# Attention: the two heads of a pair on different halves of TensorE's rows, pieces for the row maxima in couples around six averaging blocks

## The edit

Each head of a pair gets its own half of the rows: head 0's channels lie on rows 0 to 63 and head 1's on rows 64 to 127 of the operands. A piece is a product over 64 rows instead of 96. A chunk still uses all 128 rows: in the half of the other head the queries' operand holds zeros and the keys' operand ones, and the row that carries the maximum is row 96 for head 0 and row 32 for head 1. The loads of Q and K are one transfer for each head and part, 16 a pair instead of 8, and the row of maxima is two transfers instead of one. The pieces have one fixed order for all pairs: the same piece of head 0 and of head 1 directly behind one another (a couple). In every third step TensorE makes one couple, then an averaging block, then a second couple; there are six averaging blocks (four of two rounds, two of one).

```diff
-def load_head_rows(eng, p, dst, which, part, hl, qkt_dram, loaded):
-    rows = hl * 2 * DM + which * DM + (p % PAIRS) * 2 * HD
-    eng.dma_start(dst[part * HD:(part + 1) * HD].bitcast(FP32),
-                  qkt_dram[rows:rows + 2 * HD, bass.ts(p // PAIRS, SEQ)].rearrange("(h d) t -> d h t", h=2)).then_inc(loaded, 16)
+def rows_of(head):
+    return slice(head * H, (head + 1) * H)
+
+
+def load_head_rows(eng, p, dst, which, part, head, hl, qkt_dram, loaded):
+    rows = hl * 2 * DM + which * DM + ((p % PAIRS) * 2 + head) * HD
+    eng.dma_start(dst[head * H + part * HD:head * H + (part + 1) * HD, head].bitcast(FP32),
+                  qkt_dram[rows:rows + HD, bass.ts(p // PAIRS, SEQ)]).then_inc(loaded, 16)
 
 
 def load_heads(eng, p, q, k, qkt_dram, loaded):
     for part in range(4):
-        load_head_rows(eng, p, q, 0, part, part % 2, qkt_dram, loaded)
-        load_head_rows(eng, p, k, 1, part, part // 2, qkt_dram, loaded)
+        for head in range(2):
+            load_head_rows(eng, p, q, 0, part, head, part % 2, qkt_dram, loaded)
+            load_head_rows(eng, p, k, 1, part, head, part // 2, qkt_dram, loaded)
...
-    MAX_ROW = 96
+    MAX_ROW = (96, 32)
...
-    units = [[u for i in range(NC) for u in ((0, NC - 1 - i), (1, i))], [u for i in range(NC) for u in ((0, i), (1, NC - 1 - i))]]
+    couples = [(6, 0), (2, 0), (5, 0), (6, 1), (4, 0), (5, 1), (7, 0), (4, 1), (3, 0), (1, 0), (7, 1), (0, 0)]
     row_pieces = []
-    for each in units:
-        mine = []
-        for a, b in zip(each[0::2], each[1::2]):
-            (wh, wq), (nh, nq) = (a, b) if a[1] >= HALF else (b, a)
-            mine += [(wh, wq, 0, STC), (nh, nq, 0, (nq + 1) * P), (wh, wq, STC, (wq + 1) * P - STC)]
-        row_pieces.append(mine)
-    NP = len(row_pieces[0])
+    for qc, later_part in couples:
+        for head in range(2):
+            keys = (qc + 1) * P
+            row_pieces.append((head, qc, STC, keys - STC) if later_part else (head, qc, 0, min(keys, STC)))
+    NP = len(row_pieces)
+    piece_at = {(head, qc, k0): x for x, (head, qc, k0, _) in enumerate(row_pieces)}
...
-    upto = [(i + 1) * NP // NX for i in range(NX)]
-    avg_at = {1: (0, 1), 5: (2, 3), 9: (4, 5), 12: (6, 7), 16: (8, 9)}
+    avg_at = {1: (0, 1), 4: (2, 3), 7: (4, 5), 10: (6, 7), 13: (8,), 16: (9,)}
...
-                sp.dma_start(qs[s][MAX_ROW:MAX_ROW + 1].bitcast(FP32).rearrange("o h (c q) -> o (h c) q", c=NC),
-                             neg_max[:, p % 2, :].bitcast(FP32)).then_inc(row_loaded[s], 16)
+                for head in range(2):
+                    sp.dma_start(qs[s][MAX_ROW[head]:MAX_ROW[head] + 1, head].bitcast(FP32).rearrange("o (c q) -> o c q", c=NC),
+                                 neg_max[head * NC:(head + 1) * NC, p % 2, :].bitcast(FP32)).then_inc(row_loaded[s], 16)
...
-                nc.gpsimd.memset(qs[p][KS:P].bitcast(FP32), 0.0).then_inc(rows_filled, 1)
+                for head in range(2):
+                    nc.gpsimd.memset(qs[p][rows_of(1 - head), head].bitcast(FP32), 0.0).then_inc(rows_filled, 1)
...
-                nc.tensor.matmul(bank_of(p, x)[:, 0:keys], q[0:MAX_ROW, head, qc * P:(qc + 1) * P], k[0:MAX_ROW, head, k0:k0 + keys],
+                nc.tensor.matmul(bank_of(p, x)[:, 0:keys], q[rows_of(head), head, qc * P:(qc + 1) * P], k[rows_of(head), head, k0:k0 + keys],
                                  start=True, stop=True).then_inc(s_done, 1)
...
-                if live(p):
-                    for x in range(upto[i - 1] if i else 0, upto[i]):
-                        piece(p, x)
+                if live(p) and i % 3 == 1:
+                    piece(p, i // 3 * 4)
+                    piece(p, i // 3 * 4 + 1)
                 if j in avg_at and live(q - 1):
                     for r in avg_at[j]:
                         average(q - 1, r)
+                if live(p) and i % 3 == 1:
+                    piece(p, i // 3 * 4 + 2)
+                    piece(p, i // 3 * 4 + 3)
```

More of the change, by code:

```diff
@@ L1884, in attention @@
     VR = HD + 1
-    KS = 4 * HD
     STC = 4 * P
@@ L1969, in attention @@
                 ring.append((p - 1, None))
-            if p < pairs:
-                ring += [(p, x) for x in range(upto[i - 1] if i else 0, upto[i])]
+            if p < pairs and i % 3 == 1:
+                ring += [(p, x) for x in range(i // 3 * 4, i // 3 * 4 + 4)]
     place_in_ring = {entry: n for n, entry in enumerate(ring)}
@@ L1995, in row @@
                 if p < RINGQ:
-                    sp.wait_ge(rows_filled, 2 * p + 1)
+                    sp.wait_ge(rows_filled, 4 * p + 2)
                 sp.wait_ge(neg_ready, p + 1)
-                sp.dma_start(qs[s][MAX_ROW:MAX_ROW + 1].bitcast(FP32).rearrange("o h (c q) -> o (h c) q", c=NC),
-                             neg_max[:, p % 2, :].bitcast(FP32)).then_inc(row_loaded[s], 16)
+                for head in range(2):
+                    sp.dma_start(qs[s][MAX_ROW[head]:MAX_ROW[head] + 1, head].bitcast(FP32).rearrange("o (c q) -> o c q", c=NC),
+                                 neg_max[head * NC:(head + 1) * NC, p % 2, :].bitcast(FP32)).then_inc(row_loaded[s], 16)
             def store(p):
@@ L2028, in zero_rows @@
             def zero_rows(p):
-                nc.gpsimd.memset(qs[p][KS:P].bitcast(FP32), 0.0).then_inc(rows_filled, 1)
+                for head in range(2):
+                    nc.gpsimd.memset(qs[p][rows_of(1 - head), head].bitcast(FP32), 0.0).then_inc(rows_filled, 1)
             zero_rows(0)
-            pool.wait_ge(rows_filled, 1)
+            pool.wait_ge(rows_filled, 2)
             nc.gpsimd.memset(later[:], 0.0).then_inc(later_zeroed, 1)
@@ L2040, in _ @@
                 zero_rows(p)
-                nc.gpsimd.memset(ks[p][KS:P].bitcast(FP32), 1.0).then_inc(rows_filled, 1)
-            pool.wait_ge(rows_filled, 2 * RINGQ - 1)
+                for head in range(2):
+                    nc.gpsimd.memset(ks[p][rows_of(1 - head), head].bitcast(FP32), 1.0).then_inc(rows_filled, 1)
+            pool.wait_ge(rows_filled, 4 * RINGQ - 2)
             def mask(p):
@@ L2058, in _ @@
             nc.vector.memset(row_max[:], 0.0).then_inc(filled, 1)
-            nc.vector.memset(ks[0][KS:P].bitcast(FP32), 1.0).then_inc(filled, 1)
+            for head in range(2):
+                nc.vector.memset(ks[0][rows_of(1 - head), head].bitcast(FP32), 1.0).then_inc(filled, 1)
             nc.vector.memset(ps_o[:], 0.0).then_inc(filled, 1)
@@ L2063, in _ @@
                 wait(dve, maxt_done, p - 1)
-                for x, (head, qc, k0, keys) in enumerate(row_pieces[p % 2]):
+                for x, (head, qc, k0, keys) in enumerate(row_pieces):
                     dve.wait_ge(s_done, NP * p + x + 1)
@@ L2068, in _ @@
                     if k0:
-                        dve.wait_ge(piece_ready, NP * p + x - 1)
+                        dve.wait_ge(piece_ready, NP * p + piece_at[head, qc, 0] + 1)
                     floor = first_max[:, p % 2, at:at + 1] if k0 else -3.0e38
@@ L2083, in negate @@
                 if p >= 2:
-                    act.wait_ge(row_loaded[(p - 2) % RINGQ], 16 * ((p - 2) // RINGQ + 1))
+                    act.wait_ge(row_loaded[(p - 2) % RINGQ], 32 * ((p - 2) // RINGQ + 1))
                 nc.scalar.activation(neg_max[:, p % 2, :], ps_max(p), ACT.Copy, scale=-1.0).then_inc(neg_ready, 1)
@@ L2125, in piece @@
             def piece(p, x):
-                head, qc, k0, keys = row_pieces[p % 2][x]
+                head, qc, k0, keys = row_pieces[x]
                 q, k = qs[p % RINGQ], ks[p % RINGQ]
                 if x == 0:
-                    pe.wait_ge(qk_loaded[p % RINGQ], 128 * (p // RINGQ + 1))
+                    pe.wait_ge(qk_loaded[p % RINGQ], 256 * (p // RINGQ + 1))
                     if p < RINGQ:
-                        pe.wait_ge(rows_filled, 2 * p + 1)
+                        pe.wait_ge(rows_filled, 4 * p + 2)
                 bank_free(p, x)
-                nc.tensor.matmul(bank_of(p, x)[:, 0:keys], q[0:MAX_ROW, head, qc * P:(qc + 1) * P], k[0:MAX_ROW, head, k0:k0 + keys],
+                nc.tensor.matmul(bank_of(p, x)[:, 0:keys], q[rows_of(head), head, qc * P:(qc + 1) * P], k[rows_of(head), head, k0:k0 + keys],
                                  start=True, stop=True).then_inc(s_done, 1)
@@ L2143, in chunk @@
                 if i == 0:
-                    pe.wait_ge(row_loaded[p % RINGQ], 16 * (p // RINGQ + 1))
+                    pe.wait_ge(row_loaded[p % RINGQ], 32 * (p // RINGQ + 1))
                 wait(pe, exp_ready, NX * p + i - RT + 1)
@@ L2172, in _ @@
                 keep_busy(i, 4 * P)
-            pe.wait_ge(filled, 3)
+            pe.wait_ge(filled, 4)
             for step in range(LAST):
```

## The program it belongs to

```python
def _L1_attn_ref(x, W_qkv, W_o):
    ...
    Q, K, V = (to_heads(Q), to_heads(K), to_heads(V))
    Q, K = (apply_rope(Q), apply_rope(K))
    scores = jnp.einsum('bhqd,bhkd->bhqk', Q, K) / jnp.sqrt(jnp.float32(d_k))
    causal = jnp.tril(jnp.ones((S, S), dtype=bool))
    scores = jnp.where(causal, scores, -jnp.inf)
    attn = jax.nn.softmax(scores, axis=-1)
    out = jnp.einsum('bhqk,bhkd->bhqd', attn, V)
    out = out.transpose(0, 2, 1, 3).reshape(B, S, d_model)
    return jnp.einsum('bsi,oi->bso', out, W_o)
```

## Baseline

| what | before |
|---|---|
| time, median of 3 (lowest to highest) | 1652.86 us (1652.83 to 1653.16) |
| the profiled execution: time, span | 1644.97 us, 1643.2 us |
| TensorE matmul busy | 1487.4 us (91%) |
| VectorE busy | 1018.6 us (62%) |
| ScalarE busy | 736.6 us (45%) |
| matmuls for pieces (L2133), busy, first to last start | 247.8 us, 802.8 to 1260.2 us |
| VectorE's maxima (L2073), busy, two groups | 285.5 + 140.5 us |
| exponentials (L2095), busy | 313.2 us |
| matmuls for chunks (L2147), busy | 242.7 us |
| matmuls for averages (L2162), busy | 154.9 us |

### One profiled run, no edit

The page is one execution under the profiler, slowest core; times in us unless marked ns, Lnnn a source line. Parts: engine busy times, 40 slices in busy tenths (PEclk is TensorE's granted clock), DMA queues, the critical chain, the costliest instruction groups (busy, mean ns, idle before and its releaser), DMA issues. The chain is left out here.

```text
span 1643.2 us, 31228 instructions
## 1 busy us (share of the span) xinstructions
PE 1487.4 (91%) x9905; PEld 1114.3 (68%) x9905; DVE 1018.6 (62%) x3468; ACT 736.6 (45%) x1544; POOL 572.3 (35%) x994
## 2 busy tenths in 40 slices
PE   5999999983999999699799999999999597589987
PEld 3776676772999999565566666666666386468876
DVE  3345555453444444499898888888886286645558
ACT  3444444430222222345177777777777242244420
POOL 4123333344222222245532332322333165635530
PEclk9999999986999999899899999999999798889999
DMA  7001111115777777668857666667761575745556
GB/s 234 1 26 36 49 46 52 39 58 157 212 212 213 212 212 212 211 229 259 203 75 98 98 90 90 92 89 98 98 89 40 143 240 187 171 129 156 161 159 220
DMA packets 150592, 221.74 MB, mean 135 GB/s; under 512 B 23648, under 2 KB 98144, under 8 KB 150304
## 3 DMA queue, kind: packets, MB, share of 16 engines
q1 hardware_dynamic: 127904, 170.58, 45.2%
q0 software_dynamic: 13344, 36.55, 6.4%
q10 hardware_dynamic: 9184, 12.61, 2.5%
HBM read 141.16 MB, written 78.25 MB: 134 GB/s over the span
## 5 line engine op out<-in xcount | busy, mean ns | idle before, releaser
L2095 ACT ACTIVATE t_probs<-t_ps_st 128x512 f32<-128x512 f32 x576 | 313.2, 597 | 124.9 <-PE t_ps_st L2147 122.4
L2073 DVE CUSTOM_DVE_ANT_0 whole_sum<-t_ps_s,t_later 128x512 bf16<-128x512 f32 (+3 forms) x512 | 285.5, 586 | 14.0 <-PE t_ps_s L2133 11.9
L2049 POOL TENSOR_SCALAR_AFFINE_SELECT t_probs<-t_probs 128x128 f32<-128x128 f32 x512 | 137.4, 300 | 330.5 <-ACT t_probs L2095 328.9
L2133 PE MATMUL t_ps_s<-t_ks,t_qs 96*128 96x512 f32 (+3 forms) x768 | 247.8, 362 | 0.5 <-ACT t_neg_max L2085 0.5
L2147 PE MATMUL t_ps_st<-t_qs,t_ks 128*128 128x512 f32 (+3 forms) x768 | 242.7, 365 | 0.8 <-ACT t_probs L2095 0.8
L2147 PEld LDWEIGHTS t_ps_st<-t_qs,t_ks 128*128 128x128 f32 x768 | 136.8, 189 | 73.6 <-ACT t_probs L2095 40.2
L2073 DVE CUSTOM_DVE_ANT_0 whole_sum<-t_ps_s,t_later,t_first_max 128x512 bf16<-128x512 f32 (+3 forms) x256 | 140.5, 549 | 47.8 <-PE t_ps_s L2133 47.8
L2162 PE MATMUL t_ps_o<-t_probs,t_vs 128*17 128x256 f32 (+1 forms) x2560 | 154.9, 361 | 0.5 <-ACT whole_sum L2102 0.5
L2133 PEld LDWEIGHTS t_ps_s<-t_ks,t_qs 96*128 96x128 f32 x768 | 138.7, 190 | 18.0 <-DVE t_first_max L2073 1.6
L1460 POOL DMA_INDIRECT outputs_dram<-m_y,m_place x71 | 68.1, 959 | 208.8 <-DVE m_place L1535 201.1
L1490 PE MATMUL m_ps_h<-m_xt,m_w_t 128*128 128x128 f32 x1136 | 140.7, 278 | 0.0
(11 more groups left out here) (340 smaller groups left out, 2652.1 us busy)
## 6 DMA issues: line engine op xcount, KB each, us to landing
m_w_t<-in_w_dram SPq DMA_DIRECT2D x71, 512.0 KB, 4.4
t_qs<-qkt_dram SPq DMA_DIRECT2D x128, 128.0 KB, 5.6
t_ks<-qkt_dram SPq DMA_DIRECT2D x128, 128.0 KB, 5.7
m_x_t<-gathered_dram SPq DMA_DIRECT2D x79, 128.5 KB, 2.1
m_x_t<-gathered_dram SPq DMA_DIRECT2D x71, 129.0 KB, 2.1
d_ye<-outputs_dram SPq DMA_DIRECT2D x8, 1024.0 KB, 8.2
qkt_dram<-d_hi ACTq DMA_DIRECT2D x32, 256.0 KB, 5.2
qkt_dram<-d_lo SPq DMA_DIRECT2D x32, 256.0 KB, 7.2
```

What stands on the lines that cost most here:

```text
L2049: nc.gpsimd.affine_select(out=diag, in_=diag, compare_op=ALU.is_ge, fill=0.0, base=0, pattern=[[1, P]], channel_multiplier=-1).then_inc(ma ...
L2073: nc.vector.tensor_tensor_reduce(out=seen[:, (NP * p + x) % (RS + 1), 0:keys], in0=bank_of(p, x)[:, 0:keys], in1=masks, scale=1.0, scalar= ...
L2095: nc.scalar.activation(probs[:, p % 2, i // NST, base:base + STC], ps_st[(NX * p + i) % RT][:], ACT.Exp, scale=HD ** -0.5).then_inc(exp_re ...
L2133: nc.tensor.matmul(bank_of(p, x)[:, 0:keys], q[0:MAX_ROW, head, qc * P:(qc + 1) * P], k[0:MAX_ROW, head, k0:k0 + keys], start=True, stop=T ...
```

## Timing with the edit

Run time went up by 0.92%.

The kernel with the change took 1670.28 us (median of four executions; 1667.59 to 1672.18), the kernel before 1653.01 us beside it. The ratio is 1.0092, 95% interval 1.0077 to 1.0107: slower by 0.9%.

A forecast was written before the change was run, and what follows sets the result against it. The prediction took TensorE's order as the bound: -1.0 us a pair from couples and +1.4 from shape changes make +0.4, +0.5 with the sixth block; for 32 pairs 16 us, so 1669 us, range 1618 to 1712.

The forecast's parts named there:

- TensorE's order sets the pace: Attention stage: ScalarE and VectorE both wait for TensorE, 14.3 us a pair; VectorE's 12.3 us is the floor behind it.
- A couple costs 0.30 us against 0.38 for two pieces: TensorE, pieces for the maxima: two heads stream together, second weight load 0.11 us behind; 12 couples save 1.0 us a pair.
- One change of shape costs 0.1 us: TensorE, around averaging blocks and couples: changes rise from 10 to 24 a pair, adding 1.4 us.
- The sixth averaging block leaves loose ends: Attention stage on TensorE: the added block raises the sum from +0.4 to +0.5 us a pair.
- The 16 loads of heads stay off the path: Loads of heads: 16 transfers instead of 8, 0.42 us each to issue, 6.7 us a pair, cost no time.
- The strongest rival: Attention stage: couples halve the pieces' 4.6 us, passages cost nothing more; about 13 us a pair, 1615 us; faster overall 0.38.
- The opposite rival: TensorE's shape changes: each of the 14 added costs 0.2 us, giving 1710 us; slower overall 0.55.

## Review

### Why the prediction was right in its time, and wrong in three of its terms

The main cause: the change halves the time in which the columns of the pieces stream, since two heads' pieces run side by side on the array (a couple), but it puts 14 more changes of the array's shape into each pair of heads, and TensorE's order sets the pace. Summed from the trace's start times between 840 and 1250 us, the pieces' columns fell from 3.84 to 1.92 us a pair, and the idle time at changes of shape rose from 1.02 us (10 changes) to 3.72 us (24). Fewer gaps between matmuls of the full shape (96 or 128 rows, 128-column weights) give 0.6 us back; two of the twelve couples start apart for want of a free bank, which takes 0.1 us. A pair takes 14.85 us instead of 14.39; 31 pairs make +14.5 us, and the stage's filling 2.4 us more, of 17.3 us measured (1653.01 to 1670.28 us).

- TensorE's order sets the pace, with VectorE's 12.3 us a pair as the floor behind it: right as to the pace. After the change VectorE was busy 166.61 us of 200 and waited 33.5 us of them for TensorE instead of 26.5; ScalarE waited 63.5 instead of 52.8. With both pieces of a couple on the same half of the rows, where only TensorE's streaming grows, a pair took 16.67 us. The one hold that VectorE has is on the banks: it delays one couple of twelve by 0.08 us.
- A couple costs 0.30 us against 0.38 for two pieces, since the second weight load starts 0.11 us behind the first, and 1.0 us a pair is saved: wrong in the reason and less than half of the size. The 0.11 us were read from two loads on overlapping rows. Two loads on different halves took 0.18 us together, two matmuls of 0.50 us took 0.50 us. The columns alone save 1.9 us a pair; putting both pieces on the same half cost 1.82 us a pair and 59 us in all (one execution, 1729.74 us). With the gaps of 0.6 us that went with the pieces and the 0.1 us of couples that start apart, the saving is 2.4 us. The Trainium skill, "TensorE: Matmul & The Clock Gate", Part 3, has matmuls in distinct row groups start about 4 ns after each other; the trace agrees, with 3 to 4 ns between the two heads' pieces in ten of twelve couples.
- One change of shape costs 0.1 us, so 14 more cost 1.4: the mechanism right, the size too small. The added cost is 2.7 us. At every exit of a shape the array stands idle for 0.096 to 0.11 us. The Trainium skill, "TensorEngine Tiling (Array Packing)", Key Properties, says that changing the mode drains TensorE; the trace agrees by that 0.1 us. But behind the first matmul with 128-column weights in a new shape stands another 0.1 us, read as its weight load in the open (it fits the numbers; no run varied the load alone). The first averages of a block show only 0.01 us of it (0.227 us to the next four against 0.216), a run of full-shape matmuls pays it once, and a couple is first and last at once: 0.205 to 0.212 us from each couple's last column to the next start. With both pieces on the same half, one behind the other, the exit fell to 0.099 us. The same price stands in the trace of the kernel before as the 0.33 us behind the first chunk, where 0.24 is usual; the prediction quoted it and priced each change at the drain.
- The sixth averaging block leaves loose ends of 0.1 us: too simple. The new order alone, with both heads still on the old rows, took 1663.6 us against 1654.56 us, ratio 1.0057: +0.27 us a pair, more than half of the whole loss. The trace puts 0.22 us of it at the sixth block's two changes. Yet with five blocks the same order took 1664.13 us: the bare burst of four pieces behind the transpose waits 0.24 us for the bank that the transposed maxima hold. So removing the block wins nothing while the pieces come in bursts. Six blocks with the old, evenly spaced pieces weren't tried, which alone would part the two. On the new rows, five blocks were no better either (1674.96 us).
- The 16 loads of heads stay off the path: right as far as the trace shows. Chunks waited 1.5 us in the whole stage for the row of maxima, now two transfers, and nothing waited for a load of heads. No run had the new loads alone.
- The strongest rival, in which couples halve the pieces' 4.6 us and passing between halves of rows and the averaging shape costs nothing more (1615 us), had one half right: the pieces fell by 2.4 us, about half of 4.6. The other half does not hold: a passage costs 0.212 us into the averages and 0.096 us out of them. With the old order on the new rows, where pieces on half the rows alternate with full chunks, a pair took 19.7 us at full clock. Its sum was off too: 14.3 less half of 4.6 lies under the floor of 12.3 us that the prediction itself named, and 12.3 us a pair gives about 1589 us, not 1615.
- The opposite rival, 0.2 us for each of the 14 added changes and 1710 us, had the price right: 2.7 us for 14 changes is 0.19 each. It missed the time by 40 us because it kept the saving at 1.0 us.

So two terms were too small and had opposite signs, -1.0 where -2.4 was measured and +1.4 where +2.7 was, and their sum came out: with the sixth block +0.5 us a pair forecast, and with some 0.1 us of smaller things (more idle time ahead of the transpose and in the averages) +0.44 to +0.47 measured. Which effects fight was foreseen; that the time came within 2 us was luck.

What stays open: the new order with the transposed maxima in a bank of their own was not tried; all eight banks are in use. It could free one of the three couples that come apart when both couples stand ahead of the block (0.44 us late); the other two (0.17 and 0.26 us) wait for VectorE.

### What to carry to other kernels

Putting small matmuls side by side on the array pays for its columns only (here 0.16 us for an average couple) and must earn the entry and exit of its shape, here 0.3 us for a couple, of which 0.1 us goes once a second matmul follows in the same shape. Look for the gap from start to start less the columns, not for the busy time of a group: here two groups lost 74 and 45 us of busy time and the kernel became slower. Count too what a burst asks of the banks: removing changes of shape bought nothing where the next piece then had to wait for a bank.

### What the runs showed of the hardware that was not expected

- With one or two pieces on 64 rows between full-shape chunks, TensorE's granted clock fell to 1.2 GHz at 840 us and stayed there for 198 us, though its matmul line shows it busy throughout; what it did before was that same alternation, for 34 us at 2.4 GHz, with a change of shape at most of its pieces. It rose to 2.4 GHz again at 1038 us with the same work going on. This is one execution, and why the clock fell and rose is not shown. In the other orders it was at 2.4 GHz for the whole steady part.
- The idle time before a weight load after an averaging block (0.42 us) is named as a wait for VectorE, ScalarE or "issue" in turn, in all orders alike: it is the end of the averages and the change of shape (0.116 us to the last averages' start, 0.213 us of their columns, 0.096 us idle), and the name is only that of the last semaphore.
- Two matmuls on different halves of the rows start 3 to 4 ns apart, and their weight loads run side by side, 0.18 us for two. Their exit from the shape costs 0.21 us for a lone couple and 0.10 us where one piece follows another.
- Four averages of 256 columns side by side, each with 17 columns of weights, take 0.216 us until the next four start: twice their columns at 2.4 GHz.
